# Graph attention with an ffn on eight cores: VectorE's work on a graph's two units grouped, score blocks in row-half pairs, the last layernorm's root on ScalarE

## The chip, the cores and the metric

The kernel runs on one Trainium2 chip as one program on 8 cores. Each core takes 8 of the 64 graphs and shares nothing with the others. Times are device microseconds (us) of the slowest core. A profile is one execution on that core: its span runs from the first to the last instruction, and the execution's own time lies a little above its span.

## What is computed

One layer of a graph network on x (64 graphs of 128 nodes with 512 features) with a 128x128 0/1 matrix adj for each graph. All is fp32; 8 heads of 64.

```python
h = relu(layernorm(x))
eq, nk, nv = h @ Wq + bq, h @ Wk + bk, h @ Wv + bv
edge = ln(attn(eq, nk, nv, adj.T) + h) * g1 + b1
nq, ek, ev = h @ Wq2 + bq2, edge @ Wek + bek, edge @ Wev + bev
node = ln(h + attn(nq, ek, ev, adj)) * g2 + b2
out = ln(node + gelu(node @ W1 + c1) @ W2 + c2) * g3 + b3     # ffn, 2048 wide
return x + out
# attn: softmax over scores * 64**-0.5, where the mask is 0 the score is -inf
```

## The kernel before

A core's 8 graphs stand in two groups of 4 (512 rows). Every engine walks one and the same list of steps, which plain functions (`attention_steps`, `ffn_steps`) write out by hand, and picks the steps that are its own; there is no other scheduler. So the order of the steps is the order of work on each engine, and semaphores do the rest.

**Tiles.** Each large product is split into high and low parts (fp32r): a tile of 512 columns is 3 x 4 matmuls (L1002), handed out in halves of 6. `half` steps of the next projections are spread between the pieces of attention.

**Attention.** A run is one layer of one group: 4 graphs, each with two units, one for the even heads and one for the odd. A unit is 4 heads of 128x128. Per unit, in order:

- `scores` (TensorE, L1046): heads lie in pairs on the 128 partitions, so an even head uses rows 0 to 63 of the array and an odd one rows 64 to 127. One step does both units of a graph, 8 fp32 matmuls of 128 columns, each shown as two passes, and is issued at the even unit. `SCORE_ORDER` gives their order as (block, half).
- `shift` (VectorE, L884 and L888): four times mask and row maximum, then one subtraction.
- `exp` (ScalarE, L751).
- `pt` (TensorE, L1055): four transposes; `pt_evac` (ScalarE, L740) takes them out of PSUM.
- `av` (TensorE, L1068): weights by values, with a column for the sum; `norm` (VectorE, L896 and L902) divides; `add_h` (GpSimd, L633) adds h.

The list runs one unit ahead of itself: at unit u come scores (even u alone) and shift of u, then pt and pt_evac of u-1, exp of u, halves of a tile, then av, norm and add_h of u-1. At even units `apply` (ScalarE, L757, the layernorm of an earlier graph) and `h_again` (ScalarE, L746, relu of the layernorm of x, recomputed) stand between pt_evac and exp.

**Weight preparation.** During the second group 32 blocks of the ffn's weights are loaded into two buffers `x_row` (SyncE, L558), split into a high part (`prep_hi`, ScalarE, L773) and a low part (`prep_lo`, VectorE, L920). The load of block i+2 waits for the low part of block i. Low parts follow the unit's shift; high parts follow its tile.

**The ffn and the tail.** Per block f of 128 hidden features: gelu (L780, L784), split (L927, L929), the up tile of f+2, four down matmul triples (L1011). The last four blocks are held back, and a graph's share of them (`late_down`) is followed by that graph's end: `add_res` (VectorE, L934), `stats` (L940), the mean and variance in `moments` (L947), there also variance + eps (GpSimd, L659) to the power -0.5 (GpSimd, L661); `centre` (VectorE, L955: minus mean, times g3) and `out`: times the root's inverse plus x. In `SHARED_OUTS` (the last group's first two graphs) `out` is a scaling on ScalarE (L791) and an addition on GpSimd (L667); otherwise one operation on VectorE (L963). In the last group `out` of graph b-1 stands ahead of `centre` of graph b.

Of the kernel before, what the change touches and what calls it, by code (L numbers as in the profile page):

```python
# [63 lines left out]
LATE = GROUPS * FT - LATE_DOWNS  # L64
SHARED_OUTS = tuple((GROUPS - 1, b) for b in range(GB - 2))
WARM_UPS = 14
# [14 lines left out]

SCORE_ORDER = ((0, 0), (1, 0), (0, 1), (2, 0), (1, 1), (3, 0), (2, 1), (3, 1))
L0_HALVES = (2, 1, 2, 1, 2, 1, 2, 1)
# [6 lines left out]
def attention_steps(g):  # L90
# [10 lines left out]
    def tiles(kinds, gg=g):  # L101
        for kind, m in kinds:
            n = TILE_NO[(kind, gg, m)]
            halves.extend([(n, 0), (n, 1)])
# [8 lines left out]
    def finish(unit):  # L113
        out.extend([("pt", unit), ("pt_evac", unit)])
# [14 lines left out]
    for u in range(UNITS):  # L129
# [5 lines left out]
        if u == LAYER_UNITS:  # L135
            if last:
                tiles([("up", t) for t in range(EARLY_UPS)], 0)
            else:
                tiles(FIRST_TILES, 1)
        if v % 2 == 0:  # L140
            out.append(("scores", unit))
        out.append(("shift", unit))
        if u == 6:
# [3 lines left out]
        if has_prev:  # L147
            finish(unit - 1)
        if v % 2 == 0:
            if v >= 4:  # L150
                out.append(("apply", run, v // 2 - 2))
            elif layer == 0 and not first:
                out.append(("apply", run - 1, v // 2 + 2))
        if v % 2 == 0:
            out.append(("h_again", run, v // 2))
        if first and u in (5, 7):
            out.append(("relu_x", (u - 5) // 2))
        out.append(("exp", unit))
        if v in (3, 5, 7):
# [7 lines left out]
        if first and u in (2, 4):  # L167
            out.append(("ln_x", (u - 2) // 2))
        half(L0_HALVES[v] if layer == 0 else 2 if last else L1_HALVES[v])
        if last:  # L170
# [90 lines left out]
def ffn_steps():  # L261
# [41 lines left out]
    for b in range(GB):  # L303
        out.extend([("late_down", b), ("add_res", 1, b), ("stats", 1, b), ("moments", 1, b)])
        if b:
            out.append(("out", 1, b - 1))
        out.append(("centre", 1, b))
    out.append(("out", 1, GB - 1))
    return out
# [24 lines left out]
def build(nc, x, adj_by_layer, w, cols, bias_rows, n2, w1, w2, ffn_cols, ffn_rows, out):  # L334
# [10 lines left out]
    with ctx:  # L345
# [3 lines left out]
        def sem(name):  # L349
            return ctx.enter_context(nc.semaphore(name))  # L350
# [10 lines left out]
        val_v = sb("val_v", [P, GB, H, HV])  # L361
        neg_half = sb("neg_half", [P, 1])
        col, ffn_col, bias_up = sb("col", [P, 6, KT]), sb("ffn_col", [P, 2, KT]), sb("bias_up", [P, FT])
        peak, recip = sb("peak", [P, 2, HU]), sb("recip", [P, 2, HU])
        st_row, st_x = sb("st_row", [P, GB, 6]), sb("st_x", [P, GB, 6])
        mv_row, mv_x = sb("mv_row", [P, GB, 2]), sb("mv_x", [P, GB, 2])
        var_row, var_x = sb("var_row", [P, 1]), sb("var_x", [P, 1])
        ln_row = sb("ln_row", [P, GB, 2])
        ln_next, ln_cur = sb("ln_next", [P, GB, 2]), sb("ln_cur", [P, GB, 2])
        st_out, mv_out = sb("st_out", [P, 2, 6]), sb("mv_out", [P, 2, 2])  # L370
        var_out, rstd_out = sb("var_out", [P, 1]), sb("rstd_out", [P, 2])

# [65 lines left out]
        s_const, s_ident0, s_ident, s_ones = sem("s_const"), sem("s_ident0"), sem("s_ident"), sem("s_ones")  # L438
        s_bias_ev = sem("s_bias_ev")
        s_first = [sem(f"s_first{k}") for k in range(KT)]  # L440
# [143 lines left out]
        def _(pool):  # L584
            nc.gpsimd.memset(ident[:, :], 0.0).then_inc(s_ident0, 1)
            nc.gpsimd.memset(neg_half[:, :], -0.5).then_inc(s_ident0, 1)
            pool.wait_ge(s_ident0, 2)
            nc.gpsimd.affine_select(out=ident[:, :], in_=ident[:, :], compare_op=ALU.not_equal, fill=1.0,
# [29 lines left out]
            for step in steps:  # L618
# [27 lines left out]
                elif step[0] == "shift_x":  # L646
                    g, b = step[1:]
                    pool.wait_ge(s_res_in[b], g * 16 + 16)
                    nc.gpsimd.tensor_tensor(x_res[b], x_res[b], shift3[:, :], ALU.add).then_inc(s_xb, 1)
                elif step[0] == "moments":  # L650
                    g, b = step[1:]
                    n = g * GB + b
                    wait_alone(pool, s_mv_out, n + 1)
                    wait(pool, s_rstd_out, n)
                    if (g, b - 2) in SHARED_OUTS:
                        pool.wait_ge(s_scaled, b - 1)
                    else:
                        wait_alone(pool, s_out, n - 1)
                    nc.gpsimd.tensor_scalar(var_out[:, :], mv_out[:, b % 2, 1:2], LN_EPS, None, ALU.add).then_inc(s_var_out, 1)  # L659
# [10 lines left out]
        def _(act):  # L670
# [66 lines left out]
            for step in steps:  # L737
# [36 lines left out]
                elif step[0] == "gelu":  # L774
# [6 lines left out]
                    else:  # L781
# [3 lines left out]
                                             bias=bias_up[:, t:t + 1]).then_inc(s_gelu, 1)  # L785

                elif step[0] == "out" and step[1:] in SHARED_OUTS:
                    g, b = step[1:]
                    act.wait_ge(s_centred, g * GB + b + 1)
                    act.wait_ge(s_rstd_out, g * GB + b + 1)  # L790
                    nc.scalar.activation(n_row[g][b], n_row[g][b], ACT.Copy,  # L791
                                         scale=rstd_out[:, b % 2:b % 2 + 1]).then_inc(s_scaled, 1)

        @block.vector
        def _(dve):
# [76 lines left out]
            for step in steps:  # L872
# [75 lines left out]
                elif step[0] == "centre":  # L948
# [4 lines left out]
                    if n == 0:  # L953
                        dve.wait_ge(s_rows, 16 * 5)
                    nc.vector.scalar_tensor_tensor(n_row[g][b], n_row[g][b], mv_out[:, b % 2, 0:1], gain3,  # L955
                                                   ALU.subtract, ALU.mult).then_inc(s_centred, 1)
                elif step[0] == "out" and step[1:] not in SHARED_OUTS:
                    g, b = step[1:]
# [209 lines left out]
```

## Time and profile before

| | |
|---|---|
| runs | 410.41, 432.89 and 439.75 us, median 432.89 |
| the profiled execution's own time | 407.63 us |
| its span, slowest core | 405.9 us (the others from 403.9) |
| TensorE, VectorE, ScalarE, GpSimd busy | 391.9, 234.2, 172.7, 105.4 us |
| matmuls | 2132 |

In the rows further down PE is TensorE's matmuls and PEld its weight loads, DVE VectorE, ACT ScalarE, POOL GpSimd, SP SyncE; L12 is a line of the kernel. A matmul's end is modelled, so its step to the next one says more than its duration. In the chain of waits each piece ends where the next begins.

### The profile page before, as it was taken

What the parts mean: (1) busy time and instruction counts of PE and PEld (TensorE: products, weight loads), DVE (VectorE), ACT (ScalarE), POOL (GpSimd) and SP (SyncE); (2) the same over time, 40 slices, a digit from 0 to 9 for tenths busy, and PEclk for the clock granted to TensorE, in tenths of its full rate; (3) what the DMA queues carried; (4) which work ended last, traced back from release to release, by engine and by line L of the source; (5) the groups of instructions that cost most, each with busy time, mean ns of one, the idle gap of its engine ahead of it and who ended that gap; (6) DMA issues with size and microseconds to landing.
All of it is one profiled execution on the core that took longest, in us unless ns stands there. A gap on an engine that the chain in (4) does not pass through costs nothing.

```text
span 405.9 us, 6058 instructions; the slowest of 8 cores (403.9 to 405.9 us)
## 1 busy us (share of the span) xinstructions
PE 391.9 (97%) x2132; PEld 329.1 (81%) x2132; DVE 234.2 (58%) x621; ACT 172.7 (43%) x306; POOL 105.4 (26%) x157
## 2 busy tenths in 40 slices
PE   8799999999999999999999999999999999999993
PEld 8588888878888888887888888788888888888882
DVE  4626767561455478965457765763892766322166
ACT  3548456635244557766635676532420111111110
POOL 4400043221023122221002322001980128900016
PEclk9999999999999999999999999999999999999998
DMA  7996001130003143462113423323300014100002
GB/s 197 249 250 237 2 27 28 30 101 0 2 26 98 58 105 105 84 181 51 53 52 78 112 74 78 106 76 130 105 0 0 27 52 94 38 0 2 0 0 103
DMA packets 18317, 30.55 MB, mean 75 GB/s; under 512 B 2032, under 2 KB 4080, under 8 KB 18288
## 3 DMA queue, kind: packets, MB, share of 16 engines
q1 hardware_dynamic: 18288, 30.18, 26.7%
q8 instruction: 17, 0.28, 0.3%
q14 instruction: 12, 0.10, 0.1%
HBM read 27.03 MB, written 3.15 MB: 74 GB/s over the span
## 4 chain that ended last, share of the span: by engine, by line
PE 85%; DMA 4%; POOL 3%; DVE 3%; ACT 2%; issue 1%; SPq 1%; POOLq 0%; DVEq 0%
PE bank L1002 50%; PE bank L1011 19%; PE bank L1068 6%; PE bank L1046 4%; PE bank L1055 4%; DMA proj_ek<-in_w_q 3%; PE bank L971 2%; DMA x_row<-in_ffn_w 1%; ACT row L757 1%; POOL w_q_lo L607 1%; POOL row L667 1%; POOL ln_row L596 1%; POOL var_out L659 0%; SPq L513 0%; ACT w_q_hi L702 0%
## 5 line engine op out<-in xcount | busy, mean ns | idle before, releaser
L633 POOL TENSOR_TENSOR row<-row,h_row 128x256 f32<-128x256 f32 x32 | 24.0, 749 | 135.1 <-DVE row L902 135.1
L784 ACT ACTIVATE proj_k<-bank,bias_up 128x512 f32<-128x512 f32 x24 | 16.6, 690 | 79.7 <-PE bank L1002 79.7
L1002 PE MATMUL bank<-hT_hi,w_q_hi 128*128 128x512 f32 x96 | 39.6, 413 | 1.8 <-DVE w_q_lo L823 1.5
L1002 PE MATMUL bank<-hT_hi,w_q_lo 128*128 128x512 f32 x96 | 37.7, 393 | 0.0
L1002 PE MATMUL bank<-hT_lo,w_q_hi 128*128 128x512 f32 x96 | 37.4, 390 | 0.0
L927 DVE CAST act_hi<-proj_k 128x512 fp32r<-128x512 f32 x24 | 15.0, 624 | 36.5 <-PE bank L1011 36.0
L740 ACT ACTIVATE probT<-bank 128x512 f32<-128x512 f32 x32 | 19.1, 597 | 31.5 <-PE bank L1055 31.2
L884 DVE CUSTOM_DVE_ANT_0 prob<-bank,mask 128x128 f32<-128x128 f32 x128 | 29.4, 286 | 4.3 <-PE bank L1046 4.3
L751 ACT ACTIVATE prob<-prob 128x512 f32<-128x512 f32 x32 | 20.0, 625 | 23.1 <-DVE prob L888 23.1
L896 DVE RECIPROCAL recip<-bank 128x4 f32<-128x4 f32 x32 | 5.6, 176 | 36.1 <-PE bank L1068 35.9
L888 DVE TENSOR_TENSOR prob<-prob,peak 128x512 f32<-128x512 f32 x32 | 23.6, 738 | 1.1
L659 POOL TENSOR_SCALAR var_out<-mv_out 128x1 f32<-128x1 f32 x8 | 5.1, 638 | 69.3 <-DVE mv_out L947 69.3
L1002 PEld LDWEIGHTS bank<-hT_hi,w_q_hi 128*128 128x128 f32 x96 | 18.1, 188 | 6.1 <-issue 1.9
L929 DVE TENSOR_TENSOR act_lo<-proj_k,act_hi 128x512 fp32r<-128x512 f32 x24 | 22.4, 935 | 0.8
L1002 PEld LDWEIGHTS bank<-hT_hi,w_q_lo 128*128 128x128 f32 x96 | 18.0, 188 | 4.1
L1055 PE MATMUL bank<-ident,prob 128*128 128x128 f32 x128 | 20.1, 280 | 0.9 <-ACT prob L751 0.9
L1002 PEld LDWEIGHTS bank<-hT_lo,w_q_hi 128*128 128x128 f32 x96 | 18.1, 189 | 3.1
L1002 PE MATMUL bank<-hT_hi,w_k_hi 128*128 128x512 f32 x48 | 19.4, 403 | 0.0
L1002 PE MATMUL bank<-hT_hi,w_k_lo 128*128 128x512 f32 x48 | 18.9, 393 | 0.0
L1002 PE MATMUL bank<-hT_lo,w_k_hi 128*128 128x512 f32 x48 | 18.7, 390 | 0.0
L1068 PEld LDWEIGHTS bank<-val_ev,probT 128*128 128x128 f32 x128 | 16.8, 191 | 1.3
L1068 PEld LDWEIGHTS bank<-val_v,probT 128*128 128x128 f32 x128 | 16.8, 191 | 1.3
(192 smaller groups left out, 1047.8 us busy)
## 6 DMA issues: line engine op xcount, KB each, us to landing
x_row<-in_ffn_w SPq DMA_DIRECT2D x32, 256.0 KB, 2.9
h_row<-in_x SPq DMA_DIRECT2D x18, 256.0 KB, 2.8
val_v<-in_x SPq DMA_DIRECT2D x8, 256.0 KB, 3.4
x_row<-in_x SPq DMA_DIRECT2D x6, 256.0 KB, 3.6
proj_q<-in_w_v SPq DMA_DIRECT2D x4, 256.0 KB, 6.8
proj_ek<-in_w_q SPq DMA_DIRECT2D x1, 1024.0 KB, 11.7
val_ev<-in_w_k SPq DMA_DIRECT2D x1, 1024.0 KB, 16.6
proj_q<-in_w_q SPq DMA_DIRECT2D x1, 1024.0 KB, 17.1
```

What stands on the lines that cost most here:

```text
L633: nc.gpsimd.tensor_tensor(dst, dst, parity_heads(h_row[b % 2][:, :], par), ALU.add).then_inc(s_add, 1)
L740: nc.scalar.activation(probT[:, :], ps_probT[:, :], ACT.Copy).then_inc(s_pt_evac, 1)
L751: nc.scalar.activation(prob[unit % 2][:, :], prob[unit % 2][:, :], ACT.Exp, scale=SCALE).then_inc(s_exp, 1)
L784: nc.scalar.activation(act_f(f), ps_tile[n % 2][:, :], ACT.Gelu, bias=bias_up[:, t:t + 1]).then_inc(s_gelu, 1)
L884: masked = nc.vector.tensor_tensor_reduce(dst[:, j, :], src[:, j, :], mask[layer][:, v // 2, :], 1.0, LOWEST, ALU.add, ALU.max, peak[:, un ...
L888: nc.vector.tensor_tensor(dst, dst, peak[:, unit % 2, :].unsqueeze(2).broadcast_to([P, HU, P]), ALU.subtract).then_inc(s_shift, 1)
L929: nc.vector.tensor_tensor(lo, act_f(f), hi.bitcast(F32), ALU.subtract).then_inc(s_act, 1)
L1002: last = nc.tensor.matmul(ps_tile[n % 2][:, :], lhsT, rhs, start=(k == 0 and i == 0), stop=(k == KT - 1 and i == 2))
L1011: mm = nc.tensor.matmul(ps_down[b][:, :], a[:, b * P:(b + 1) * P], c[t], start=(start and i == 0), stop=(stop and i == 2))
L1046: mm = nc.tensor.matmul(ps_scores[par][:, j * P:(j + 1) * P], q[half, j, b * P:(b + 1) * P], k[half, j, b * P:(b + 1) * P], start=True, st ...
L1055: last = nc.tensor.transpose(ps_probT[:, j * P:(j + 1) * P], prob[unit % 2][:, j * P:(j + 1) * P], ident[:, :])
L1068: last = nc.tensor.matmul(ps_av[par][:, j * HV:(j + 1) * HV], probT[:, j * P:(j + 1) * P], (val_ev if layer else val_v)[:, b, 2 * j + par, ...
```

## The change

- **Scores**: `SCORE_ORDER` now takes both halves of a block one after the other. Except for a run's first graph, the scores of the next graph are issued one unit earlier, at the odd unit ahead of its halves, so behind the pt of the unit before.
- **VectorE**: the shifts of a graph's two units stand together at the even unit; none is left at the odd one.
- **ScalarE**: except at a run's first unit, exp follows pt_evac directly, ahead of apply and h_again.
- **The tail**: a third graph joins `SHARED_OUTS`. In the last group the root is ScalarE's: Sqrt of variance + eps, with eps as a [128,1] tile, and a reciprocal on VectorE, the new step `invert`. For each graph the order is now moments, centre, invert, out. GpSimd keeps its power for the first group.
- **Addresses**: eps and std_out are two new small tiles, and three old ones become one, so that what is placed behind them, the ffn's operands among it, keeps its address.

```diff
-SHARED_OUTS = tuple((GROUPS - 1, b) for b in range(GB - 2))
+SHARED_OUTS = tuple((GROUPS - 1, b) for b in range(GB - 1))
-SCORE_ORDER = ((0, 0), (1, 0), (0, 1), (2, 0), (1, 1), (3, 0), (2, 1), (3, 1))
+SCORE_ORDER = tuple((j, par) for j in range(HU) for par in range(2))
@@ attention_steps, per unit
+        if v == 0:
+            out.append(("scores", unit))
         if v % 2 == 0:
-            out.append(("scores", unit))
-        out.append(("shift", unit))
+            out.extend([("shift", unit), ("shift", unit + 1)])
         if u == 6:
             out.append(("turned", "edge", g, 0))
         prep_lo()
         has_prev = v > 0 or (u == 0 and not first)
         if has_prev:
             finish(unit - 1)
+        if v:
+            out.append(("exp", unit))
...
         if v % 2 == 0:
             out.append(("h_again", run, v // 2))
+        if v == 0:
+            out.append(("exp", unit))
         if first and u in (5, 7):
             out.append(("relu_x", (u - 5) // 2))
-        out.append(("exp", unit))
...
+        if v in (1, 3, 5):
+            out.append(("scores", unit + 1))
         half(L0_HALVES[v] if layer == 0 else 2 if last else L1_HALVES[v])
@@ ffn_steps, the tail
-        out.extend([("late_down", b), ("add_res", 1, b), ("stats", 1, b), ("moments", 1, b)])
-        if b:
-            out.append(("out", 1, b - 1))
-        out.append(("centre", 1, b))
-    out.append(("out", 1, GB - 1))
+        out.extend([("late_down", b), ("add_res", 1, b), ("stats", 1, b), ("moments", 1, b), ("centre", 1, b),
+                    ("invert", 1, b), ("out", 1, b)])
@@ tiles
-        neg_half = sb("neg_half", [P, 1])
+        neg_half, eps, std_out = sb("neg_half", [P, 1]), sb("eps", [P, 1]), sb("std_out", [P, 2])
-        var_row, var_x = sb("var_row", [P, 1]), sb("var_x", [P, 1])
-        var_out, rstd_out = sb("var_out", [P, 1]), sb("rstd_out", [P, 2])
+        variances, rstd_out = sb("variances", [P, 3]), sb("rstd_out", [P, 2])
+        var_row, var_x, var_out = (variances[:, i:i + 1] for i in range(3))
@@ gpsimd
+            nc.gpsimd.memset(eps[:, :], LN_EPS).then_inc(s_ident0, 1)
-                elif step[0] == "moments":
+                elif step[0] == "moments" and step[1] == 0:
@@ scalar
+                elif step[0] == "moments" and step[1] == 1:
+                    n = GB + step[2]
+                    act.wait_ge(s_mv_out, n + 1)
+                    if step[2] == 0:
+                        act.wait_ge(s_ident, 1)
+                    act.wait_ge(s_rstd_out, n - 1)
+                    nc.scalar.activation(std_out[:, n % 2:n % 2 + 1], mv_out[:, n % 2, 1:2], ACT.Sqrt,
+                                         bias=eps[:, :]).then_inc(s_std_out, 1)
@@ vector
+                elif step[0] == "invert":
+                    g, b = step[1:]
+                    dve.wait_ge(s_std_out, b + 1)
+                    if b >= 2:
+                        dve.wait_ge(s_scaled, b - 1)
+                    nc.vector.reciprocal(rstd_out[:, b % 2:b % 2 + 1], std_out[:, b % 2:b % 2 + 1]).then_inc(s_rstd_out, 1)
```

## Rows read from the trace of the kernel before

**Rows 1.** The page, part 1: busy us, share of the span, instructions.

```profile
PE 391.9 (97%) x2132; PEld 329.1 (81%) x2132; DVE 234.2 (58%) x621; ACT 172.7 (43%) x306; POOL 105.4 (26%) x157
```

**Rows 2.** What TensorE's weight loads waited for, 40 to 399 us: total, times, longest.

```profile
PEld bank L971 <- ACT row L757: 1.5, 2, 1.2
PEld bank L1011 <- DVE act_lo L929: 1.4, 2, 1.2
...
PEld bank L1055 <- ACT prob L751: 1.1, 2, 0.7
```

**Rows 3.** The chain of waits, 100 to 128 us: start, us, what.

```profile
111.46 1.19 PE bank L1046 x16
112.65 0.59 PE bank L1055 x4
113.24 2.77 PE bank L1002 x12
116.01 0.84 PE bank L1068 x8
116.85 0.44 PE bank L1055 x4
```

**Rows 4.** Score passes (L1046) from 111.38 on: us, PE busy (xpasses), PEld busy (xloads).

```profile
111.38:111.43 0.05, 0.04 (x2) 0.04 (x2) 1.00 0.00 0
...
111.38:111.85 0.47, 0.46 (x7) 0.46 (x9) 1.00 0.00 0
...
111.38:112.40 1.02, 1.01 (x16) 1.01 (x16) 1.00 0.00 0
```

**Rows 5.** The chain of waits, 200 to 212 us.

```profile
205.04 2.97 PE bank L1002 x12
```

**Rows 6.** VectorE's timeline, 212 to 217.4 us: start, us, operation [idle before].

```profile
212.10 0.18 DVE L896 RECIPROCAL recip<-bank 128x4 f32<-128x4 f32 x1 [2.69 <-PE bank L1068]
...
213.19 0.29 DVE L884 CUSTOM_DVE_ANT_0 prob<-bank,mask 128x128 f32<-128x128 f32 x1 [0.37 <-PE bank L1046]
...
214.77 0.68 DVE L920 TENSOR_TENSOR w_q_lo<-x_row,w_q_hi 128x512 fp32r<-128x512 f32 x1
```

**Rows 7.** ScalarE's timeline, 217 to 242 us.

```profile
224.41 0.63 ACT L773 ACTIVATE w_q_hi<-x_row 128x512 fp32r<-128x512 f32 x1 [3.01 <-DMA x_row<-in_ffn_w]
...
225.43 0.80 ACT L757 ACTIVATE row<-row,ln_row 128x512 f32<-128x512 f32 x1
...
226.84 0.61 ACT L751 ACTIVATE prob<-prob 128x512 f32<-128x512 f32 x1
```

**Rows 8.** VectorE's timeline, 387 to 404 us.

```profile
397.98 0.75 DVE L955 SCALAR_TENSOR_TENSOR row<-row,mv_out,x_row 128x512 f32<-128x512 f32 x1
...
400.48 0.18 DVE L947 BATCH_NORM_AGGREGATE mv_out<-st_out 128x2 f32<-128x6 f32 x1 [0.20 <-DVE st_out L940]
...
401.28 0.75 DVE L955 SCALAR_TENSOR_TENSOR row<-row,mv_out,x_row 128x512 f32<-128x512 f32 x1
402.55 0.75 DVE L963 SCALAR_TENSOR_TENSOR row<-row,rstd_out,val_v 128x512 f32<-128x512 f32 x1 [0.52 <-DVE row L955]
```

**Rows 9.** ScalarE's timeline, 387 to 404 us.

```profile
394.11 0.72 ACT L791 ACTIVATE row<-row,rstd_out 128x512 f32<-128x512 f32 x1 [5.66 <-POOL rstd_out L661]
```

**Rows 10.** GpSimd's timeline, 387 to 404 us.

```profile
399.44 1.26 POOL L667 TENSOR_TENSOR row<-row,val_v 128x512 f32<-128x512 f32 x1
```

**Rows 11.** VectorE's timeline, 150 to 154 us.

```profile
151.75 1.26 DVE L888 TENSOR_TENSOR prob<-prob,peak 128x512 f32<-128x512 f32 x1
```

**Rows 12.** GpSimd's timeline, 151 to 153 us.

```profile
151.72 0.75 POOL L633 TENSOR_TENSOR row<-row,h_row 128x256 f32<-128x256 f32 x1
```

**Rows 13.** ScalarE's timeline, 0 to 7 us.

```profile
0.72 1.28 ACT L673 ACT_TABLE_LOAD   x1 [0.72 <-PEq L1158]
5.91 0.81 ACT L673 ACTIVATE x_row<-x_row,ln_next 128x512 f32<-128x512 f32 x1 [3.90 <-POOL ln_next L598]
```

**Rows 14.** The weight loads of L558, 196 to 262 us.

```profile
DMA to landing us min/median/max: 2.6/2.8/4.0
```

More of the change, by code:

```diff
@@ L438, in build @@
         s_const, s_ident0, s_ident, s_ones = sem("s_const"), sem("s_ident0"), sem("s_ident"), sem("s_ones")
-        s_bias_ev = sem("s_bias_ev")
+        s_bias_ev, s_std_out = sem("s_bias_ev"), sem("s_std_out")
         s_first = [sem(f"s_first{k}") for k in range(KT)]
@@ L586, in _ @@
             nc.gpsimd.memset(neg_half[:, :], -0.5).then_inc(s_ident0, 1)
-            pool.wait_ge(s_ident0, 2)
+            nc.gpsimd.memset(eps[:, :], LN_EPS).then_inc(s_ident0, 1)
+            pool.wait_ge(s_ident0, 3)
             nc.gpsimd.affine_select(out=ident[:, :], in_=ident[:, :], compare_op=ALU.not_equal, fill=1.0,
@@ L654, in _ @@
                     wait(pool, s_rstd_out, n)
[L655 to L658, printed above, removed]
+                    wait_alone(pool, s_out, n - 1)
                     nc.gpsimd.tensor_scalar(var_out[:, :], mv_out[:, b % 2, 1:2], LN_EPS, None, ALU.add).then_inc(s_var_out, 1)
```

## The prediction

> **What bounds the kernel now.** I read the head of the page first: TensorE is busy for 391.9 of 405.9 us, 97%, while VectorE stands at 58% and ScalarE at 43% [rows 1]. Busy is not yet bound, so the second view is what TensorE itself waits for between 40 and 399 us: 1.5 us for ScalarE's row (the two bridges between layers), 1.4 us for VectorE's low part at the first down projection, 1.1 us for ScalarE's exponential, 4.0 us in all [rows 2]. So making VectorE or ScalarE finish earlier can give back no more than those 4.0 us, however much work is moved. What else can move the time is TensorE's own time, which is where the score matmuls stand, and the tail after the last matmul, where TensorE is done. I take the three in turn.
>
> **A: the scores.** Between two other kinds of work the 16 passes (8 fp32 matmuls of 64 rows) take 1.19 us [rows 3]. How they are paired is seen by counting the passes begun since the group's first: 2 after its first moment, 7 after 0.47 us, all 16 after 1.02 us [rows 4]. Four steps in which both halves of the array begin a pass would have given 8 instead of 7: one half misses one turn, and nine steps are needed where eight would do. A step is about 0.11 us, which is also what a transposed block costs in a run of four (0.44 us) [rows 3]. The new order puts the two halves of each row block next to each other, so I take the missed turn as won: 16 groups (4 graphs a run, 4 runs) x 0.10 = 1.6 us.
>
> The same edit moves 12 of the 16 groups (all but each run's first) from ahead of the transposes to behind them, directly ahead of a projection tile. What follows the 64-row passes pays for it: transposes take 0.59 us behind scores and 0.44 elsewhere [rows 3], a whole tile 2.97 us behind scores [rows 5] and 2.77 elsewhere [rows 3]. Before: 1.19 + 0.59 + 2.77 = 4.55. After, at the old price of the passes: 0.44 + 1.19 + 2.97 = 4.60. That is 0.05 x 12 = 0.6 us lost. **Net of A: -1.0 us**, between -1.8 (0.11 a group won, the position free) and +0.6 (no turn won).
>
> A page of the Trainium skill, "TensorE: Matmul & The Clock Gate" (Part 3: Packing small matmuls — row/col tiling), says that matmuls start and end strictly in program order. By that rule the old order, which begins with two blocks of one half, could not have two passes running in its first moment; the trace has two [rows 4], so here it does not hold as stated. What it would make of the new order is the first rival below.
>
> **B: VectorE's two units at once, the exponential sooner.** Per unit VectorE runs four masked maxima and a subtraction, 1.58 us from the first to the next operation [rows 6]. The count is unchanged; two of them now stand together at the even unit, and none at the odd one. What is queued behind the second on VectorE is the low part of a prepared ffn weight, a value tile's eviction and the normalisation of the unit before: each 1.58 us later at even units, each 1.58 us earlier at odd ones. On ScalarE the exponential moves ahead of the layernorm's apply and of the second relu at even units. The trace shows what that is worth: in the last layer ScalarE sat 3.01 us waiting for a weight's DMA, then evicted, applied (225.43) and did the relu before the exponential at 226.84 [rows 7]. The two in front cost 226.84 - 225.43 = 1.41 us, and TensorE's two waits on the exponential are 0.7 us at longest [rows 2]. With the exponential 1.41 us earlier both are gone: -1.1 us. The 1.5 us of the bridges and the 1.4 us at the first down projection hang on the last unit's normalisation, add, layernorm factors and apply, whose order the change leaves alone. In other places the exponential is not waited for, and the gain there is nothing. GpSimd's add and SyncE's loads of x keep their order; SyncE's weight loads move with the low parts they wait for, which is the second rival. **B: -1.1 us**, and up to +2.9 there.
>
> **C: the tail.** Now the last block's moments are done at 400.66, its centring starts only at 401.28 because the previous block's output stands ahead of it, and the final operation waits until 402.55 for GpSimd's power [rows 8]. After the change the previous output is ScalarE's and GpSimd's, so centring can start at 400.70 and end at 401.45. The root of a [128,1] on ScalarE is not in the trace; even a whole row takes ScalarE 0.72 us [rows 9], so between zero and 0.72 it fits under the 0.75 of centring. VectorE's reciprocal of four columns from PSUM takes 0.18 us [rows 6]; I take that, with 0.07 for the hand-over. The final operation would begin at 401.70 instead of 402.55, 0.85 us sooner.
>
> Against it: the third block's add of 1.26 us on GpSimd [rows 10] now runs into that centring. Centring of the third block ends at 398.73 [rows 8]; the reciprocal 0.18, ScalarE's scaling 0.72, hand-overs 0.1: GpSimd runs from about 399.7 to 401.0. A two-operand VectorE operation that begins inside a GpSimd add ended at 153.01, 0.54 us behind the add's end at 152.47, and took 1.26 us [rows 11, 12]. So centring would end at 401.0 + 0.54 = 401.5, only 0.05 late. Were GpSimd 0.6 us later, most of the gain would be gone. "SBUF — State Buffer" in the Trainium skill (Who interferes with whom) states this as a lock that whoever comes first holds for its whole instruction; by it and by the row alike the cost here is 0.05 us. **C: -0.8 us**, between -0.9 and 0.
>
> New waits: VectorE's reciprocal waits for ScalarE, with the next block's residual add queued behind; the root is ready while VectorE centres, so nothing is lost. The root needs another table. A table load takes 1.28 us and can run ahead of the wait of the operation it serves: at the start it ran at 0.72 while its operation began at 5.91 [rows 13]. ScalarE is idle for 5.66 us before the tail's scalings begin [rows 9], so I cost it at nothing; uncovered it would delay the first of four blocks, not the last. The constant for the root is one more small GpSimd write under the first weight DMA: nothing. The merged little tiles keep the addresses of what follows: nothing.
>
> **Sum.** The profiled execution took 407.63 us, 405.9 of span and 1.7 around it. -1.0 - 1.1 - 0.8 = -2.9 gives 404.7 on that clock. The runs shown are 410.41, 432.89 and 439.75: the profiled one is 2.8 below the lowest and 25 below the median, and no row of its trace accounts for the distance. Against the lowest run the sum gives 407.5. I predict **406**, midway; as a change it is -2.9 us, -0.7%.
>
> **The rivals.**
> 1. No turn is won in the scores. If passes began strictly in program order, the second half could begin only with the first half's second pass, and eight matmuls of two passes would take 2 x 4 + 1 = 9 steps: as many as now. A is then +0.6 and the sum 407.63 + 0.6 - 1.1 - 0.8 = 406.3 on the profiled clock. For it: nine steps is what is measured for an order that pairs already. Against it: the two passes at once.
> 2. Slower: a late weight load takes the place of the wait on the exponential. ScalarE takes its work in order, and a weight's high part stands ahead of the eviction of the transposes. At an even unit of the last layer the load is released after the normalisation (taken as 0.6; its reciprocal is 0.18), two shifts (2 x 1.58) and a low part (0.7) [rows 6]: 4.5 us after the preceding unit's values. It lands 2.6 to 4.0 us later [rows 14], at 7.1 to 8.5; the high part and the eviction behind it take 1.02 (224.41 to 225.43) [rows 7], so 8.1 to 9.5. TensorE wants the eviction after transposes, tile, values, transposes, scores (1.09, and 0.20 for the tile behind them) and tile: 0.44 + 2.77 + 0.84 + 0.44 + 1.3 + 2.77 = 8.56 [rows 3]. It decides at a landing of about 3.0 us. At 4.0 each of three places (even units 2 and 4, and the loads of 5) stops TensorE for 0.96: B is +2.9, and 407.63 - 1.0 + 2.9 - 0.8 = 408.7. For it: the 3.01 us that ScalarE already waits there [rows 7], and a median landing of 2.8. Against it: the odd units' loads leave earlier and no longer two beside a load of x.
> 3. Better: the remaining 2.9 us of waits shrink too, as VectorE is free of shifts in a layer's last unit: 404.7 - 2.9 = 401.8. Against it: the chains there are GpSimd's and ScalarE's.
>
> **How the numbers follow.** Forecast 0.55, rival 1 0.20, rival 2 0.14, rival 3 0.06, something unseen 0.05. About 2% (8 us) is what a measurement of this kernel tells from no change; no case reaches it on either side, so within 2% has 0.92 and faster and slower 0.04 each. From the cases the range is 402 to 409 on the profiled clock, and 412 with the distance to the lowest run; as two of three runs lie far above, unexplained, I carry the upper end to the median less 2.9, 430, and round to 431.
>
> **What would show it.** Right: 16 score groups of about 1.08 us, eight passes begun in four steps; a tile of 2.97 us behind most of them; no TensorE wait on the exponential; a final operation that begins 0.85 us sooner after the last matmul. Wrong: score groups still at 1.19; transposes' evictions behind long DMA waits on ScalarE, with TensorE waiting for them; a centring of 1.3 us beside GpSimd's add; more than one extra table load.

## The result and the profile after

Over 11 runs of each, the changed kernel takes 407.1 us (lowest 406.2) and the kernel before 410.2 us (lowest 408.6), each a median. Their ratio is **0.9943 [0.9925, 0.9962]**, which is 2.3 us less (1.6 to 3.1). The ratios here leave out runs in which one die ran slower at a lower clock. The forecast was 406 us and -0.7%, the measurement -0.57%: sign and size agree. That is in part luck. By the stages measured below, the step list, forecast at -0.5 us, costs some 0.75 us inside the whole, and about half of that miss was made up because the order of the scores and the tail together gave 3.05 us instead of the 2.4 forecast.

The profiled execution took 407.72 us, with a span of 405.7 us on the slowest core (7) and 402.5 to 404.2 us on the others. Core 7 lost its extra time at the start. TensorE's work is what it was:

```profile
PE 392.0 (97%) x2132; PEld 326.8 (81%) x2132; DVE 233.5 (58%) x624; ACT 174.7 (43%) x312; POOL 103.5 (26%) x151
```

This answers [rows 1]. Since the sums tell nothing, I cut the span at fixed events: the first score pass of each run, the first down matmul, the last matmul, the end. The table has medians over the 8 cores of one profiled execution, in us; every later kernel is given as its difference from the first line. "Run 4" reaches to the first down matmul.

| | run 1 | run 2 | run 3 | run 4 | ffn | tail |
|---|---|---|---|---|---|---|
| kernel before | 61.25 | 39.25 | 62.70 | 44.62 | 149.98 | 7.44 |
| changed kernel | -0.39 | -0.31 | +0.05 | -0.94 | 0 | -0.72 |
| order of scores alone | -0.55 | -0.47 | -0.42 | -0.86 | 0 | -0.01 |
| step list alone | +0.07 | +0.05 | +0.34 | -0.63 | 0 | 0 |
| tail alone | 0 | 0 | 0 | -0.52 | +0.03 | -0.73 |
| exponential sooner alone | 0 | 0 | +0.59 | -1.17 | 0 | 0 |
| changed kernel again | -0.42 | -0.31 | -0.02 | -0.81 | 0 | -0.74 |
| low part between the shifts | -0.17 | -0.31 | -0.04 | -1.09 | 0 | -0.68 |
| scores ahead of transposes | -0.59 | -0.49 | -0.21 | -0.90 | 0 | -0.73 |
| order and tail | -0.55 | -0.47 | -0.43 | -0.90 | 0 | -0.71 |
| the same, exponential sooner in second layers | -0.55 | -0.47 | -0.43 | -1.70 | 0 | -0.72 |
| both mends of the step list | -0.24 | -0.49 | -0.20 | -0.76 | +0.01 | -0.70 |
| all of one half first | +1.77 | +1.77 | +1.78 | +0.78 | -0.01 | -0.02 |
| three small tiles not merged | -0.39 | -0.30 | -0.03 | -0.85 | +3.15 | -0.91 |

Two warnings on reading it. The stretch ahead of run 1 is left out: it waits for the first loads and lies between 38.8 and 43.1 us over the cores of all these kernels. And run 4 of the kernel before ranges from 43.78 to 44.87 us over its cores, 43.6 to 45.3 in the kernel whose tail alone is changed: differences there under about 0.5 us mean nothing, as the -0.52 of that kernel shows, which has the old attention. Runs 1 and 2, the ffn and the tail agree from core to core within about 0.1 us, but for single cores.

The passes of one score group on core 7, the window counted from the group's first pass (columns as in [rows 4]):

```profile
118.24:118.29 0.05, 0.05 (x2) 0.05 (x2) 1.00 0.00 0
118.24:118.71 0.47, 0.47 (x8) 0.47 (x10) 1.00 0.00 0
118.24:119.15 0.91, 0.91 (x16) 0.91 (x16) 1.00 0.00 0
```

Eight passes have begun where [rows 4] has seven, and all sixteen 0.11 us earlier. The turn is won.

TensorE's weight loads, 40 to 399 us, core 7, the answer to [rows 2]:

```profile
PEld bank L1063 <- issue: 3.1, 15, 0.4
PEld bank L1085 <- ACT probT L741: 1.5, 4, 0.6
PEld bank L988 <- ACT row L758: 1.5, 2, 1.2
PEld bank L1028 <- DVE act_lo L939: 1.4, 2, 1.3
```

The bridges and the first down projection wait as before. The 1.1 us for the exponential are gone, and 1.5 us for the eviction of the transposes (L741) have come: 2.0 us on core 0, 0.9 to 1.2 on cores 1 to 5, 0.4 on core 6. The kernel before has 0.5 and 0.3 us of it on two cores and none on the others. The first line belongs to the scores' new place: the loads of the score passes (L1063) now stand 15 times with no releaser in the profile, where the kernel before has

```profile
PEld bank L1046 <- issue: 1.4, 5, 0.4
```

Core 0 shows where the wait on the eviction comes from. First ScalarE, 226 to 231 us, the answer to [rows 7]:

```profile
228.76 0.63 ACT L774 ACTIVATE w_ek_hi<-x_row 128x512 fp32r<-128x512 f32 x1 [1.79 <-DMA x_row<-in_ffn_w]
229.30 0.58 ACT L741 ACTIVATE probT<-bank 128x512 f32<-128x512 f32 x1
229.78 0.62 ACT L752 ACTIVATE prob<-prob 128x512 f32<-128x512 f32 x1
```

Then VectorE, 220.5 to 227 us:

```profile
220.11 0.68 DVE L807 BATCH_NORM_STATS2 st_row<-row 128x6 f32<-128x512 f32 x1
...
221.44 0.43 DVE L912 TENSOR_TENSOR row<-bank,recip 128x256 f32<-128x256 f32 x1
221.78 0.28 DVE L894 CUSTOM_DVE_ANT_0 prob<-bank,mask 128x128 f32<-128x128 f32 x1
...
222.74 1.06 DVE L898 TENSOR_TENSOR prob<-prob,peak 128x512 f32<-128x512 f32 x1
...
225.29 0.69 DVE L930 TENSOR_TENSOR w_q_lo<-x_row,w_q_hi 128x512 fp32r<-128x512 f32 x1
```

And TensorE, 219.5 to 230.5 us:

```profile
220.01 1.10 PE L1085 MATMUL bank<-val_ev,probT 128*128 128x65 f32 x8
220.95 0.61 PE L1072 MATMUL bank<-ident,prob 128*128 128x128 f32 x4
...
229.26 0.39 PE L1019 MATMUL bank<-hT_hi,w_k_lo 128*128 128x512 f32 x1
229.93 0.77 PE L1085 MATMUL bank<-val_ev,probT 128*128 128x65 f32 x5 [0.28 <-ACT probT L741]
```

Read these three in order. The low part that releases the next weight load stands behind two shifts (221.78 to 225.29) and ends at 225.98. The load lands 2.8 us later, at 228.76; ScalarE has stood idle for 1.79 us by then, with the eviction behind the load in its queue. TensorE begins its last tile matmul at 229.26 and wants the evicted transposes a matmul's step later, at 229.49, but their eviction begins at 229.30 only. The first weights by values start at 229.93, 0.44 us late; at the next such place, 234.83, they are 0.74 late. The first shift's subtraction takes 1.06 us where the second takes 0.69: it begins inside an addition of GpSimd (222.51 to 223.25) and ends 0.55 us behind it.

The tail on VectorE, 394 to 408 us, core 7, the answer to [rows 8]:

```profile
401.04 0.18 DVE L957 BATCH_NORM_AGGREGATE mv_out<-st_out 128x2 f32<-128x6 f32 x1 [0.20 <-DVE st_out L950]
401.26 0.94 DVE L965 SCALAR_TENSOR_TENSOR row<-row,mv_out,x_row 128x512 f32<-128x512 f32 x1
402.13 0.15 DVE L973 RECIPROCAL rstd_out<-std_out 128x1 f32<-128x1 f32 x1
402.37 0.75 DVE L980 SCALAR_TENSOR_TENSOR row<-row,rstd_out,val_v 128x512 f32<-128x512 f32 x1
```

From the end of the moments to the final operation it now takes 402.37 - 401.22 = 1.15 us; in [rows 8] it took 1.89. ScalarE's part, 383 to 408 us, the answer to [rows 9, 13], is covered, and its root is small:

```profile
388.27 0.69 ACT L785 ACTIVATE proj_k<-bank,bias_up 128x512 f32<-128x512 f32 x1 [2.03 <-PE bank L1019]
388.98 1.28 ACT L795 ACT_TABLE_LOAD   x1
393.06 0.30 ACT L795 ACTIVATE std_out<-mv_out,eps 128x1 f32<-128x1 f32 x1 [2.80 <-DVE mv_out L957]
...
401.26 0.29 ACT L795 ACTIVATE std_out<-mv_out,eps 128x1 f32<-128x1 f32 x1 [0.94 <-DVE mv_out L957]
```

GpSimd's third addition, 394 to 408 us, the answer to [rows 10]:

```profile
400.40 1.26 POOL L668 TENSOR_TENSOR row<-row,val_v 128x512 f32<-128x512 f32 x1 [1.51 <-ACT row L801]
```

It ends at 401.66, in the midst of the last centring, which takes 0.94 us instead of 0.75 and ends 0.54 us behind the addition. On all eight cores it is 0.55.

### The profile page after: what moved, and what is told of

It is laid out like the page before. It is cut to its first block and busy times, and to the rows that moved or that the text cites. A ratio compares the mean times of both kernels' runs of the same rounds, so it can differ in the third digit from the quotient of the medians.

```text
span 405.7 us, 6060 instructions; the slowest of 8 cores (402.5 to 405.7 us)
## 1 busy us (share of the span) xinstructions
PE 392.0 (97%) x2132; PEld 326.8 (81%) x2132; DVE 233.5 (58%) x624; ACT 174.7 (43%) x312; POOL 103.5 (26%) x151
## 3 DMA queue, kind: packets, MB, share of 16 engines
HBM read 27.03 MB, written 3.15 MB: 74 GB/s over the span
## 5 line engine op out<-in xcount | busy, mean ns | idle before, releaser
L741 ACT ACTIVATE probT<-bank 128x512 f32<-128x512 f32 x32 | 19.0, 593 | 22.7 <-PE bank L1072 22.6
L807 DVE BATCH_NORM_STATS2 st_row<-row 128x6 f32<-128x512 f32 x16 | 11.1, 692 | 10.5 <-POOL row L637 10.5
```

What stands on the lines that cost most here:

```text
L741: nc.scalar.activation(probT[:, :], ps_probT[:, :], ACT.Copy).then_inc(s_pt_evac, 1)
L807: nc.vector.bn_stats(st, src).then_inc(s_bn, 1)
```

## The experiments

The theory was the prediction's own, split in its three parts. The rivals: no turn is won; the exponential's gain is lost to waits behind late weight loads; the tail's gain is lost beside GpSimd. Ratios are to the kernel before on the same chip, with their 95% intervals.

**The order of the scores alone.** The kernel before with

```diff
-SCORE_ORDER = ((0, 0), (1, 0), (0, 1), (2, 0), (1, 1), (3, 0), (2, 1), (3, 1))
+SCORE_ORDER = tuple((j, par) for j in range(HU) for par in range(2))
```

> The kernel before with the new order of the score blocks alone; their place in the list, VectorE's and ScalarE's order and the tail are as before. Theory: a score group loses one of nine steps, 1.19 to 1.09 us, in all 16 groups, and nothing else changes: -1.6 us, ratio 0.996. Rival (passes begin strictly in program order, nine steps either way): groups stay at 1.19 us and the time at 1.000.

Measured: 406.8 us, **0.995 [0.993, 0.997]**. The chain of waits, 100 to 128 us, beside [rows 3]:

```profile
112.13 1.09 PE bank L1046 x16
113.22 0.58 PE bank L1055 x4
113.81 2.75 PE bank L1002 x12
116.56 0.84 PE bank L1068 x8
117.41 0.44 PE bank L1055 x4
```

1.09 against 1.19 us, and the pieces behind are within 0.02 us of the old ones. Four groups should give -0.4 a run; the table has -0.55, -0.47 and -0.42. On core 1 every group of runs 2 and 3 gives 0.10 us and the first of run 1 gives 0.22; the rest is small drift between the groups. On this kernel's slowest core the wait on the exponential is lower too, with no step moved:

```profile
PEld bank L1055 <- ACT prob L751: 0.6, 2, 0.3
```

That isn't shown to come from the order. Over the eight cores this wait is 0.3 to 1.4 us here, 0.3 to 1.4 in the kernel before and 0 to 1.7 in the one whose tail alone is changed, so [rows 2] caught one value of a spread.

**The step list alone.** The kernel before with the changed kernel's `attention_steps` (scores one unit earlier, shifts together, exponential sooner), but the old order of scores and the old tail.

```diff
+        if v == 0:
+            out.append(("scores", unit))
         if v % 2 == 0:
-            out.append(("scores", unit))
-        out.append(("shift", unit))
+            out.extend([("shift", unit), ("shift", unit + 1)])
...
+        if v:
+            out.append(("exp", unit))
...
```

> The kernel before with the new list of attention steps alone (scores one unit earlier behind the transposes, VectorE's two shifts together, exponential sooner); the old order of score blocks and the old tail. Theory from the trace after: the place of the scores costs 0.05 us in 12 groups (+0.6), the waits on the exponential go (-1.1), and waits of the value matmuls on the eviction of the transposes, behind late weight loads, come (+1.3): +0.8 us, ratio 1.002. Rival, as in the prediction: the waits go and none come, -0.5 us, 0.999.

Measured: 408.59 us, **1.0009 [0.9991, 1.0027]**, where the prediction's terms give 0.6 - 1.1 = -0.5 us. The list by itself brings nothing; runs 1 to 3 lose 0.46 us in sum. TensorE waits on its slowest core for the eviction, no longer for the exponential:

```profile
PEld bank L1074 <- ACT probT L746: 1.8, 3, 0.8
```

**The tail alone.** The changed kernel with the old step list and the old order of scores.

```diff
+        if v % 2 == 0:
+            out.append(("scores", unit))
+        out.append(("shift", unit))
-        if v % 2 == 0:
-            out.extend([("shift", unit), ("shift", unit + 1)])
...
```

> The kernel before with the new tail alone (root on ScalarE, reciprocal on VectorE, third shared output, eps and the merged small tiles); attention as before. Theory: from the last matmul to the end 7.44 us become 6.72, -0.7 us, ratio 0.998, and no other stage moves. Rival: the early table load or the moved small tiles cost something in another stage, and the ratio is 1.000 or above.

Measured: 408.17 us, **0.9992 [0.9975, 1.001]**: the time decides nothing. The tail itself does, -0.73 us and alike on all eight cores (6.66 to 6.73 us against 7.40 to 7.56).

**The exponential sooner, alone.** The kernel before with only that step moved.

```diff
             finish(unit - 1)
+        if v:
+            out.append(("exp", unit))
...
+        if v == 0:
+            out.append(("exp", unit))
...
-        out.append(("exp", unit))
```

> The kernel before with the exponential ahead of apply and the second relu alone; scores and shifts stay where they were. Theory: the two waits on the exponential in the last layer go and no weight load is later than before, so no new wait comes: -1.1 us, ratio 0.997. Rival: the wait moves to the eviction of the transposes even with VectorE's order unchanged, because ScalarE sits behind the weight's DMA either way: 0 us, 1.000.

Measured: 408.23 us, **0.9988 [0.9972, 1.0005]**, and the table shows why the sum hides the step: -1.17 us in run 4, as wanted, +0.59 in run 3. In run 4 little comes in place of the wait on the exponential: 0.15 to 0.46 us for the eviction on five cores, none on three. So the exponential's place alone doesn't bring the waits of the step list. In run 3 one unit's shift comes late, as it does in the kernel before. VectorE on core 1, 146 to 154 us:

```profile
149.97 1.25 DVE L891 TENSOR_TENSOR prob<-prob,peak 128x512 f32<-128x512 f32 x1
```

It begins inside an addition of GpSimd (149.93 to 150.67) and ends 0.55 us behind it. ScalarE, 150 to 155 us:

```profile
151.24 0.64 ACT L754 ACTIVATE prob<-prob 128x512 f32<-128x512 f32 x1 [1.41 <-DVE prob L891]
151.78 0.80 ACT L760 ACTIVATE row<-row,ln_row 128x512 f32<-128x512 f32 x1
152.49 0.80 ACT L749 ACTIVATE h_row<-h_row,ln_cur 128x512 f32<-128x512 f32 x1
153.19 0.67 ACT L719 ACTIVATE proj_q<-bank,col 128x512 f32<-128x512 f32 x1
153.77 0.61 ACT L776 ACTIVATE w_q_hi<-x_row 128x512 fp32r<-128x512 f32 x1
154.29 0.58 ACT L743 ACTIVATE probT<-bank 128x512 f32<-128x512 f32 x1
```

ScalarE holds its 1.41 us of idle time ahead of the exponential. In the old order apply and relu would have filled most of it. Now they come behind, and with them the eviction that TensorE wants: it stands for 0.45 us behind the matmul of 154.24, and this one place makes 0.55 of the 0.59 us. Moved work pushes all that stands behind it by the wait that it brings along.

**The changed kernel as a yardstick**, unchanged, timed together with the next three.

> The changed kernel as it is, as the yardstick for the runs beside it. Expected 0.9943 of the kernel before, as measured already; both theories say the same.

Measured: 406.63 us, **0.9962 [0.9937, 0.9987]**.

**The low part between the two shifts.** If late weight loads take the exponential's gain, releasing them one shift earlier should end the new waits.

```diff
         if v % 2 == 0:
-            out.extend([("shift", unit), ("shift", unit + 1)])
+            out.append(("shift", unit))
         if u == 6:
             out.append(("turned", "edge", g, 0))
         prep_lo()
+        if v % 2 == 0:
+            out.append(("shift", unit + 1))
```

> The changed kernel with VectorE's low part of the prepared weight put between the two shifts of the even unit instead of behind both. Theory (the value matmuls' waits in the last layer come from weight loads that leave one shift too late): loads of the even units leave 1.58 us sooner, the two waits of 0.44 and 0.75 us of the last layer shrink to 0.2 or less in all, the last layer is 0.8 us shorter than the changed kernel's: 0.992 of before. Rival (the loads are late because ScalarE's high parts are late, in a circle): the load leaves no earlier, 0.994.

Measured: 406.06 us, **0.994 [0.9917, 0.9962]**. The waits on the eviction are gone on five cores, the slowest among them, and 0.3 to 0.5 us on the other three, where the yardstick has 1.0 to 2.2. The cause of these waits is shown. In time the mend is worth little: run 4's -1.09 against -0.81 is less than that stretch can tell, and run 1 loses 0.25, for a reason that wasn't followed.

**The scores ahead of the transposes.** The prediction charges 0.05 us a group for the scores' new place. Here they come ahead of pt again, still one unit early.

```diff
+        if v in (1, 3, 5):
+            out.append(("scores", unit + 1))
         if has_prev:
             finish(unit - 1)
...
-        if v in (1, 3, 5):
-            out.append(("scores", unit + 1))
         half(L0_HALVES[v] if layer == 0 else 2 if last else L1_HALVES[v])
```

> The changed kernel with the scores of the odd unit issued ahead of that unit's transposes, so that transposes and not a tile follow them. Theory: 0.05 us a group back in 12 groups by the rows of before (2.97 against 2.77 for a tile, 0.59 against 0.44 for transposes), runs 1 to 3 shorter by 0.15 each and -0.6 in all: 0.9929. Rival: the place costs nothing that is not hidden, or scores ahead wait for VectorE's maxima: 0.9943 or above.

Measured: 405.86 us, **0.9926 [0.9901, 0.9952]**. Against the yardstick runs 1 to 3 are shorter by 0.17, 0.18 and 0.19 us, three groups each: 0.06 a group. The loads of the score passes stand 4 times again (1.4 us in all); in their place the scores wait 0.7 us for VectorE's maxima on every core. The eviction's waits stay (1.8 us on the slowest core), so this gain is apart from the one above.

**Order and tail, old step list.** The changed kernel with the old `attention_steps`, so that what the list costs inside the whole is seen.

```diff
-        if v == 0:
-            out.append(("scores", unit))
         if v % 2 == 0:
-            out.extend([("shift", unit), ("shift", unit + 1)])
+            out.append(("scores", unit))
+        out.append(("shift", unit))
...
```

> The kernel before with the new order of score blocks and the new tail, and the old list of attention steps: the change without what it does to VectorE and to the exponential. Theory (the step list gives nothing net): -1.6 for the scores and -0.7 for the tail, -2.3 us, 0.9943, the same as the whole change within 0.1%. Rival (the step list gives what the prediction says, -1.1 + 0.6 net -0.5): 0.9956, slower than the whole change.

Measured: 405.53 us, **0.9919 [0.989, 0.9948]**, lower than the yardstick beside it, though the two intervals overlap a little. By the table the step list costs 0.16 in run 1, 0.16 in run 2 and 0.48 in run 3, and gives nothing that can be seen in run 4.

**The same, with the exponential sooner in the second layers only** (runs 2 and 4; run 4 is where it paid). The edit is against the version just above.

```diff
+        sooner = layer == 1 and v > 0
+        if sooner:
+            out.append(("exp", unit))
...
-        out.append(("exp", unit))
+        if not sooner:
+            out.append(("exp", unit))
```

> The kernel before with the new score order, the new tail and the exponential ahead of apply and the second relu in second layers only; scores and shifts stay where they were. Theory (the exponential in front helps where weight loads hold ScalarE up, the last layer, and harms where the shift is what is late, first layers): the last run shortens by a further 0.7 us against the version with order and tail alone, none of the other stages moves, -3.0 us or more, 0.990 to 0.992. Rival (the last layer's time is set by when its loads land, whatever ScalarE's order): the same as order and tail alone, 0.992 to 0.994.

Measured: 404.47 us, **0.9918 [0.9889, 0.9946]**, the lowest median of all. The exponential's waits are gone, and the eviction's too but for 0.2 to 0.5 us on three cores, not the slowest; on that core the waits on another engine that are left begin with

```profile
PEld bank L986 <- ACT row L756: 1.5, 2, 1.2
PEld bank L1026 <- DVE act_lo L937: 1.4, 2, 1.2
```

Run 4 takes 42.89 to 43.28 us on the eight cores, below every core of the kernel before. It beats that kernel. Against the changed kernel its stages are 1.56 us shorter in sum, while the intervals of the two ratios overlap, and the two weren't timed side by side: that it beats the changed kernel is likely, not shown.

**Both mends of the step list together**: low part between the shifts, scores ahead of the transposes.

```diff
-            out.extend([("shift", unit), ("shift", unit + 1)])
+            out.append(("shift", unit))
...
+        if v % 2 == 0:
+            out.append(("shift", unit + 1))
...
+        if v in (1, 3, 5):
+            out.append(("scores", unit + 1))
...
-        if v in (1, 3, 5):
-            out.append(("scores", unit + 1))
```

> The changed kernel with both repairs: the low part between the two shifts and the scores of odd units ahead of the transposes. Theory: the two gains are of different engines and add, run 1 to 3 shorter by 0.2 each and the last run by 0.3: 0.3% below the changed kernel, 0.992 of before. Rival (scores ahead of the transposes make the eviction of the transposes later, so waits take back what the place gives): no better than either alone, 0.993 to 0.994.

Measured: 405.91 us, **0.994 [0.992, 0.9959]**: no better than either. The two are not independent: on every core the scores now wait 0.97 us for VectorE's maxima, 0.18 with the low part alone and 0.70 with the scores' place alone. Mending the list place by place wasn't seen to reach what leaving it out does.

**All of one half first.** The kernel before with four blocks of one half, then four of the other, to see how far a free half of the array may run ahead of the order.

```diff
-SCORE_ORDER = ((0, 0), (1, 0), (0, 1), (2, 0), (1, 1), (3, 0), (2, 1), (3, 1))
+SCORE_ORDER = tuple((j, par) for par in range(2) for j in range(HU))
```

> The kernel before with the four blocks of one half of the array first and the four of the other behind. Theory (the halves have queues of their own, but the second half's passes can be drawn ahead only so far): more than nine steps and fewer than fifteen, a group of 1.3 to 1.8 us, 16 groups 2 to 10 us longer. Rival 1 (strict program order): fifteen steps, 1.8 us a group. Rival 2 (the halves run freely): eight or nine steps, no change.

One execution beside the kernel before: 414.95 us, runs 1 to 3 longer by 1.77 us each. A group on core 1 in the chain of waits, 100 to 128 us:

```profile
114.03 1.64 PE bank L1046 x16
115.67 0.59 PE bank L1055 x4
```

And passes begun in a group on core 0:

```profile
113.54:113.59 0.05, 0.05 (x1) 0.05 (x1) 1.00 0.00 0
113.54:114.01 0.47, 0.47 (x4) 0.47 (x5) 1.00 0.00 0
113.54:114.56 1.02, 1.02 (x12) 1.02 (x13) 1.00 0.00 0
```

In the first 0.47 us one half works alone; its fifth pass, at 0.55 us, has the first pass of the other half beside it, 5 ns later. By strict order that pass, the ninth, could begin only with or behind the eighth: 15 turns; with the halves free of each other it would begin at once: 8. The trace has 13: its sixteen passes begin at 13 moments, when two that begin within 6 ns are counted as one. Which half a pass belongs to is read from the list, as the trace doesn't name it. So a matmul for the free half does begin ahead of its place, but only of one that has not begun: here when two of the other half stand before it, the third under way and the fourth still to come. So it is in [rows 4], where the third of the list begins at once, with the first under way and the second to come.

**Three small tiles not merged.** The prediction held that the addresses of what follows cost nothing because they are kept. Here they are not: three tiles take three places of 32 bytes, two more than the merged one. What follows is placed at multiples of 128, so everything from `proj_q2` and `act_hi` on starts 128 bytes later. The six weight tiles, `hT` and `eT` lie ahead and stay.

```diff
-        variances, rstd_out = sb("variances", [P, 3]), sb("rstd_out", [P, 2])
-        var_row, var_x, var_out = (variances[:, i:i + 1] for i in range(3))
+        rstd_out = sb("rstd_out", [P, 2])
+        var_row, var_x, var_out = (sb(n, [P, 1]) for n in ("var_row", "var_x", "var_out"))
```

> The changed kernel with three small tiles of their own instead of the merged one, so that what is placed behind them moves by 64 bytes in each partition. Theory: addresses cost nothing, 0.994 to 0.996 of before, ffn stage 150.0 us. Rival (the merge is there because the ffn's operands lose time at another address): the ffn stage is longer by 1 us or more, 0.997 or above.

Measured: 409.18 us, **1.0022 [1.0003, 1.0041]**: the whole gain of the change is gone, and the table has it in one place, +3.15 us in the ffn, 3.1 to 3.3 on every core; the attention isn't touched. Groups of matmuls, 260 to 380 us, core 0 (busy us, mean ns of one), first the changed kernel:

```profile
L1028 PE MATMUL bank<-w_ev_lo,act_hi 128*128 128x512 f32 x31 | 12.1, 389 | 0.0
...
L1019 PE MATMUL bank<-nT_b_hi,w_q_hi 128*128 128x512 f32 x24 | 9.3, 389 | 0.0
```

then with the tiles apart:

```profile
L1028 PE MATMUL bank<-w_ev_lo,act_hi 128*128 128x512 f32 x32 | 12.6, 395 | 0.0
...
L1019 PE MATMUL bank<-nT_b_hi,w_q_hi 128*128 128x512 f32 x21 | 8.3, 395 | 0.0
```

Each of these is 6 ns longer. The steps tell the same: 227.4 ns from one down matmul to the next on core 0, 232.4 with the tiles apart. From the first down matmul on there are 648 matmuls of 512 columns; 4.9 ns for each make the 3.15 us.

The same two traces narrow it, over all eight cores. Where one of a matmul's two operands lies in a moved tile (`eT` with `act`, `nT_b` with the weights), its step went from 227.1 to 233.0 ns; where both or neither do (`w_end` with `act`, `hT` with the weights), from 226.9 to 229.2. So what counts is mainly where the two operands lie to each other. In the attention's tiles neither operand has moved, and there the stages stay.

## Why the prediction came out as it did

**A, the order of the scores: right.** -0.10 us a group was forecast and measured, by the turn that was to be won. Rival 1, no turn won, is refuted. The page "TensorE: Matmul & The Clock Gate" of the Trainium skill (Part 3: Packing small matmuls — row/col tiling) has matmuls start in program order; the measured 13 turns, neither 15 nor 8, side with it for that list but for one matmul, the first of the free half, which began ahead of the one before it.

**A, their place: right.** 0.05 us a group was forecast, 0.06 measured by moving them back.

**B, the exponential sooner: wrong.** The step that failed is "both are gone: -1.1 us". They went, but what is late next was priced at nothing: the eviction of the transposes behind a late weight load, 0.4 to 2.0 us a core. That is rival 2's mechanism, and putting the low part between the shifts removed it. Its condition was off, though. It put the load's release 4.5 us behind the values and so needed a landing of 3.0 us. The release came 225.98 - 220.95 = 5.0 us behind, taking the start of the next transposes as the values' end; 0.37 of the difference is the subtraction that met GpSimd's addition. TensorE wanted the eviction 8.5 us behind, as reckoned (229.49). So a landing of 2.8 us was already late, and single waits of 0.2 to 1.0 us came of it, where the rival's 0.96 needed a landing of 4.0. Secondly "in other places the exponential is not waited for, and the gain there is nothing" missed the loss there: with the exponential ahead, ScalarE stands idle for a late shift while ready work queues behind, +0.59 us in run 3. All in all the list that was worth -0.5 (with the scores' place) measures +0.4 alone by its ratio (-0.4 to +1.1), and about +0.75 inside the whole by the stages.

**C, the tail: right**, -0.72 for -0.8. The root takes 0.29 us and the table load is covered, as argued. The centring beside GpSimd's addition came 0.2 us late, not 0.05. The price per meeting was read rightly, an end 0.54 us behind the addition's; what was off is when the addition ends: 0.34 us behind the last moments by the working, 0.43 to 0.46 on the eight cores. With the three small tiles apart it ended at 0.25 to 0.29, and that tail is shorter still (-0.91).

**The addresses: a price that was never worked out.** "Nothing" holds only as long as they are kept. Keeping them is worth 3.15 us, more than the whole change, and neither the sum nor the range looked at it.

**The sum.** Measured by the stages after the start: -0.39 - 0.31 + 0.05 - 0.94 - 0.72 = -2.3. Some 0.5 of run 4's share may be chance, as the kernel with the tail alone shows, and B's prize was a chance value from the start: the waits on the exponential that the forecast took as 1.1 us are 0.3 to 1.4 over the cores of the kernel before. So the measured -2.3 is the order of the scores and the tail; the step list took some of it back.

**What stays open.** Why a shift of 128 bytes between two operands lengthens a matmul's step by 6 ns, and why those that kept their distance still take 2 more: no run here moved one tile by itself. What the step list gives or takes in run 4 is under the spread of that stretch. Why it costs 0.48 us in run 3 is shown in part (the place of the scores, 0.18, and the exponential that waits); run 3 differs from core to core there (62.65 to 63.07 us), and the shares weren't parted further.

## What to carry to other kernels

Price a removed wait by what is late next on the engine that was waited for: an operation moved ahead in a queue brings its own wait along, and all that was ready behind it pays. Look for the gain stage by stage, since here one stage gave 1.17 us and another took 0.59 under a ratio that said nothing; and read a small wait on every core before pricing it. When a tile is added, compare the addresses of the operands behind it before anything else is credited or blamed.

## What the runs showed of the hardware

- A 64-row fp32 matmul of the idle half of the array began ahead of one matmul of the other half that had not begun, no more. Eight take 1.09 us for alternating halves, 1.19 with two of one half in front, 1.64 with four.
- Tiles 128 bytes further on made 512-column matmuls slower: 233 against 227 ns a step where one of the two operands had moved, 229 where both or neither had.
- A subtraction of 128x512 on VectorE with both operands in SBUF that began 0.15 us or more before the end of a GpSimd addition ended 0.55 us behind that end: 15 of 15 in the attention (core 0 of the kernel before, core 7 of the changed one, core 1 of the exponential alone), which took 0.71 to 1.26 us instead of 0.69. The last centring did so on all eight cores.
- A root of 128x1 on ScalarE takes 0.29 us, and its table load of 1.28 us ran right behind the last gelu, 4 us ahead of the root.
